# Bias products over 32 rows each, in row groups of TensorE, in an adapter kernel

### What is the reference?

```python
# x: (64, 128, 1024) f32; role: (64,), drawn from {1, 2} of R = 3 roles; H = 1024, K = 512
h = einsum('bsh,bhk->bsk', x, W_down[role]) + b_down[role][:, None, :]
h = gelu(h, approximate=False)
u = einsum('bsk,bkh->bsh', h, W_up[role]) + b_up[role][:, None, :]
y = x + u
mean = y.mean(-1); var = ((y - mean) ** 2).mean(-1)
return (y - mean) * rsqrt(var + 1e-5) * gamma[role][:, None, :] + beta[role][:, None, :]
```

### What was edited?

The biases come as 96 rows of 512: rows 0 to 31 hold b_down, 32 to 63 the first half of b_up, 64 to 95 its second half, nine rows used in each group and the rest zero. `z_rows` and `u_rows` repeat the role's mask in all three groups. Each bias matmul contracts over the 32 rows of its group. The down biases of sequences 3, 6 and 7 come ahead of their products (`start=True`), and so do both up biases of sequence 7; the others stay at the end. The biases are staged in one sequence's row in place of three, a memset goes, and one wait of GpSimd moves two loads later.

```diff
-BIAS_ROWS = R * PARTS
+GROUP = 32
+BIAS_ROWS = 3 * GROUP
...
+    g = p % GROUP
+    c[:, LESS_FIRST] = -(g % PARTS >= 1).astype(np.float32)
+    c[:, LESS_SECOND] = -(g % PARTS >= 2).astype(np.float32)
     c[:, FIRST_ROW:ROLE_ROWS] = p[:, None] == PARTS * np.arange(R)
-    c[:, ROLE_ROWS:CONSTS] = p[:, None] // PARTS == np.arange(R)
+    c[:, ROLE_ROWS:CONSTS] = (g[:, None] // PARTS == np.arange(R)) & (p[:, None] < BIAS_ROWS)
...
-        spare = rows[0:BIAS_ROWS, N - 3:N, :].rearrange("p n h -> p (n h)")
-        bias_in = spare[:, 0:K + H]
-        bias_part = spare[:, K + H:3 * (K + H) // 2].bitcast(BF16)
+        spare = rows[0:BIAS_ROWS, N - 1, :]
+        bias_in = spare[:, 0:K]
+        bias_part = spare[:, K:K + K // 2].bitcast(BF16)
 
...
             pool.memset(bound[:, :], 0.0).then_inc(bias_cleared, 1)
-            pool.memset(bias_rows[:, :].bitcast(F32), 0.0).then_inc(bias_cleared, 1)
...
-            pool.wait_ge(bias_ready, 1)
             load_half(5, X)
             load_half(6, X)
+            pool.wait_ge(bias_ready, 1)
             load_half(7, X)
...
                 dve.wait_ge(second_part, 1)
-                dve.wait_ge(bias_cleared, 2)
                 dve.scalar_tensor_tensor(out=bias_rows[0:BIAS_ROWS, :], in0=bias_part,
                                          scalar=const[0:BIAS_ROWS, LESS_SECOND:LESS_SECOND + 1],
                                          in1=bias_in, op0=ALU.mult, op1=ALU.add).then_inc(bias_ready, 1)
...
-            def add_b_down(s):
+            def group(n):
+                return slice(n * GROUP, (n + 1) * GROUP)
+
+            def b_down(s, first=False):
                 pe.wait_ge(bias_ready, 1)
                 pe.wait_ge(zrow_ready, 1 if s < FLOATS else s)
-                pe.matmul(z_ps[:, s % 2, :], z_rows[:, 0 if s < FLOATS else s, :], bias_rows[:, 0:K],
-                          start=False, stop=True).then_inc(z_done, 1)
+                if first:
+                    pe.wait_ge(h_ready, s - 1)
+                return pe.matmul(z_ps[:, s % 2, :], z_rows[group(0), 0 if s < FLOATS else s, :], bias_rows[group(0), :],
+                                 start=first, stop=True, skip_group_check=True)
+
+            def b_up(s, n, first=False):
+                return pe.matmul(u_ps[:, s % 2, n * BANK:(n + 1) * BANK], u_rows[group(n + 1), s, :],
+                                 bias_rows[group(n + 1), :], start=first, stop=True, skip_group_check=True)
 
             def float_down(s, inserts=()):
 
...
                     if c == 0:
                         pe.wait_ge(xT_loaded[s], DMA)
                     pe.matmul(z_ps[:, s % 2, :], transposed(s)[:, c * P:(c + 1) * P], staged(0, c * K, K),
-                              start=(c == 0), stop=False)
-                add_b_down(s)
+                              start=(c == 0), stop=(c == HC - 1), skip_group_check=True)
+                b_down(s).then_inc(z_done, 1)
 
             def down(s, inserts=()):
+
+                bias_first = s in (SECOND, 6, 7)
+                if bias_first:
+                    b_down(s, True)
                 pe.wait_ge(h_ready, s - 1)
                 pe.wait_ge(xlo_ready, s - FLOATS + 1)
                 for c in range(HC):
...
 
                         pe.wait_ge(wlo_ready, FIRST_PIECE[2] + c // (HC // 2) + 1)
                     for a, w in PASSES:
-                        pe.matmul(z_ps[:, s % 2, :], x16[:, s % 2, a, c * P:(c + 1) * P],
-                                  w_at(rank[s], DOWN, w, c * K, K),
-                                  start=(c == 0 and a == HI and w == HI), stop=False)
-                add_b_down(s)
+                        last = pe.matmul(z_ps[:, s % 2, :], x16[:, s % 2, a, c * P:(c + 1) * P],
+                                         w_at(rank[s], DOWN, w, c * K, K),
+                                         start=(c == 0 and a == HI and w == HI and not bias_first),
+                                         stop=(c == HC - 1 and a == LO), skip_group_check=True)
+                if not bias_first:
+                    last = b_down(s)
+                last.then_inc(z_done, 1)
 
             def up(s, inserts=()):
                 if s >= 2:
                     pe.wait_ge(y_ready, s - 1)
-                pe.wait_ge(hlo_ready, s + 1)
-                last = s == N - 1
 
                 def product(c, a, w, n):
-                    pe.matmul(u_ps[:, s % 2, n * BANK:(n + 1) * BANK], hT[:, s % HTRING, a, c, :],
-                              w_at(rank[s], UP, w, c * H + n * BANK, BANK),
-                              start=(c == 0 and a == HI and w == HI), stop=False)
-
-                def add_b_up(n):
-                    if n == 0:
-                        pe.wait_ge(urow_ready, s + 1)
-                    return pe.matmul(u_ps[:, s % 2, n * BANK:(n + 1) * BANK], u_rows[:, s, :],
-                                     bias_rows[:, K + n * BANK:K + (n + 1) * BANK], start=False, stop=True)
-
-                if last:
+                    last = s == N - 1
+                    return pe.matmul(u_ps[:, s % 2, n * BANK:(n + 1) * BANK], hT[:, s % HTRING, a, c, :],
+                                     w_at(rank[s], UP, w, c * H + n * BANK, BANK),
+                                     start=(c == 0 and a == HI and w == HI and not last),
+                                     stop=(c == KC - 1 and a == LO), skip_group_check=True)
+
+                if s == N - 1:
+                    pe.wait_ge(urow_ready, s + 1)
+                    for n in range(H // BANK):
+                        b_up(s, n, True)
+                    pe.wait_ge(hlo_ready, s + 1)
                     for n in range(H // BANK):
                         for c in range(KC):
                             for a, w in PASSES:
-                                product(c, a, w, n)
-                        add_b_up(n).then_inc(last_u_done, 1)
+                                p = product(c, a, w, n)
+                        p.then_inc(last_u_done, 1)
                     return
+                pe.wait_ge(hlo_ready, s + 1)
                 for c in range(KC):
                     for at, insert, what in inserts:
                         if at == c:
...
                     for a, w in PASSES:
                         for n in range(H // BANK):
                             product(c, a, w, n)
-                add_b_up(0)
-                add_b_up(1).then_inc(u_done, 1)
+                pe.wait_ge(urow_ready, s + 1)
+                b_up(s, 0)
+                b_up(s, 1).then_inc(u_done, 1)
 
...
+    by_group = np.stack([np.asarray(L0_cond_b_down), *np.split(np.asarray(L0_cond_b_up), 2, 1)])
+    biases = np.zeros((H // K + 1, GROUP, K), np.float32)
+    biases[:, 0:R * PARTS] = np.repeat(by_group, PARTS, 1)
+    biases = biases.reshape(BIAS_ROWS, K)
+
...
-        "biases": np.repeat(np.concatenate([np.asarray(L0_cond_b_down), np.asarray(L0_cond_b_up)], 1), PARTS, 0),
+        "biases": biases,
```

More of the change, by code:

```diff
@@ L89, in constants @@
     c[:, HALVES:LESS_FIRST] = np.tile(2 * p[:, None] + np.arange(2), (1, N))
-    c[:, LESS_FIRST] = -(p % PARTS >= 1).astype(np.float32)
-    c[:, LESS_SECOND] = -(p % PARTS >= 2).astype(np.float32)
+    g = p % GROUP
+    c[:, LESS_FIRST] = -(g % PARTS >= 1).astype(np.float32)
+    c[:, LESS_SECOND] = -(g % PARTS >= 2).astype(np.float32)
     c[:, FIRST_ROW:ROLE_ROWS] = p[:, None] == PARTS * np.arange(R)
-    c[:, ROLE_ROWS:CONSTS] = p[:, None] // PARTS == np.arange(R)
+    c[:, ROLE_ROWS:CONSTS] = (g[:, None] // PARTS == np.arange(R)) & (p[:, None] < BIAS_ROWS)
     return c
@@ L99, in adapter @@
     H = x.shape[1] // 2
-    K = biases.shape[1] - H
+    K = biases.shape[1]
     HC, KC = H // P, K // P
@@ L104, in adapter @@
     XRING, HTRING = 6, 3
-    assert x.shape[0] == N * P and K == BANK and H == 2 * BANK and biases.shape == (BIAS_ROWS, K + H)
+    assert x.shape[0] == N * P and K == BANK and H == 2 * BANK and biases.shape == (BIAS_ROWS, K)
     with ExitStack() as ctx:
@@ L118, in adapter @@
         stage = sb("stage", [P, WSIZE], F32)
-        bias_rows = sb("bias_rows", [P, K + H], BF16)
+        bias_rows = sb("bias_rows", [P, K], BF16)
         role_mask = sb("role_mask", [P, R, P], BF16)
@@ L584, in split_biases @@
                 dve.wait_ge(biases_loaded, DMA)
-                dve.tensor_reduce(bmax[0:BIAS_ROWS, :], bias_in[:, 0:K], AX_X, ALU.max,
+                dve.tensor_reduce(bmax[0:BIAS_ROWS, :], bias_in, AX_X, ALU.max,
                                   apply_absolute_value=True).then_inc(bmax_ready, 1)
```

### What does the profiler show before the change?

One profiled execution on the slowest core, in us unless ns is written; L12 is line 12 of the kernel. 1 busy time (PEld: TensorE's weight loads), 2 busy tenths in 40 slices (PEclk: granted clock), 3 DMA queues, 4 the chain that ended last, 5 costly groups with the idle time before them and its releaser, 6 DMA issues.

```text
span 138.7 us, 1624 instructions; the slowest of 8 cores (131.9 to 138.7 us)
## 1 busy us (share of the span) xinstructions
PE 99.7 (72%) x434; PEld 45.2 (33%) x434; DVE 88.8 (64%) x192; ACT 68.1 (49%) x95; POOL 46.5 (34%) x54
## 2 busy tenths in 40 slices
PE   0000395997897998992798999499999999996000
PEld 0000131443333353431343545244444544442000
DVE  0540693148987944069984789656999599359830
ACT  4000632399969966358199995295036132140000
POOL 4057797720077078500000100311011728201730
PEclk9999999999999999999999999999999999999955
DMA  0008899999999999999897100030003330610303
GB/s 4 27 0 236 185 267 344 366 340 314 305 172 180 389 261 320 411 311 162 234 339 267 57 0 0 2 149 5 0 0 151 151 152 6 260 45 0 146 5 151
DMA packets 5355, 23.29 MB, mean 168 GB/s; under 512 B 857, under 2 KB 857, under 8 KB 4194
## 3 DMA queue, kind: packets, MB, share of 16 engines
q0 software_dynamic: 5040, 23.07, 53.3%
q1 hardware_dynamic: 306, 0.11, 0.4%
HBM read 18.98 MB, written 4.19 MB: 167 GB/s over the span
## 4 chain that ended last, share of the span: by engine, by line
PE 33%; DVE 24%; DMA 11%; ACT 11%; issue 9%; another core or an unknown queue 4%; POOL 3%; DVEq 1%; POOLq 1%; SPq 0%; ACTq 0%
PE u_ps L944 19%; PE z_ps L932 10%; DVE weights L650 10%; DMA stage<-w_down,half_at 8%; ACT weights L391 5%; DMA const<-consts 3%; ACT weights L395 2%; DVE hT L701 2%; DVE rows L745 2%; DVE rows L737 2%; PE u_ps L951 2%; POOL stage L281 1%; PE hT_ps L896 1%; ACT x L408 1%
## 5 line engine op out<-in xcount | busy, mean ns | idle before, releaser
L944 PE MATMUL u_ps<-weights,hT 128*128 (+1 forms) x192 | 43.9, 379 | 1.1 <-DVE weights L650 1.1
L932 PE MATMUL z_ps<-weights,x 128*128 (+1 forms) x144 | 32.6, 379 | 3.7 <-DVE x L670 2.6
L915 PE MATMUL z_ps<-stage,xT 128*128 128x512 f32 x32 | 16.4, 655 | 18.0 <-DMA xT<-x,half_row_at 16.3
L944 PEld LDWEIGHTS u_ps<-weights,hT 128*128 128x128 f16 x192 | 18.4, 98 | 22.4 <-issue 1.1
L932 PEld LDWEIGHTS z_ps<-weights,x 128*128 128x128 f16 x144 | 13.9, 98 | 20.1 <-issue 5.4
L307 POOL DMA_INDIRECT out<-rows,row_at x8 | 9.1, 1138 | 31.6 <-DVE rows L745 31.4
L303 POOL TENSOR_TENSOR norm<-norm,minus_half 128x1 f32<-128x1 f32 x8 | 6.4, 804 | 30.0 <-ACT norm L437 29.6
L391 ACT ACTIVATE weights<-stage 128x1024 bf16<-128x1024 f32 (+1 forms) x6 | 8.0, 1333 | 16.5 <-DMA stage<-w_down,quarter_at 14.0
L434 ACT ACTIVATE spread<-rows,moments 128x1024 bf16<-128x1024 f32 x7 | 8.0, 1143 | 15.4 <-DVE moments L713 15.4
L915 PEld LDWEIGHTS z_ps<-stage,xT 128*128 128x128 f32 x32 | 6.2, 207 | 25.6 <-issue 22.1
L745 DVE SCALAR_TENSOR_TENSOR rows<-rows,norm,gamma_beta_at 128x1024 f32<-128x1024 f32 x8 | 10.3, 1284 | 3.1 <-POOL norm L303 2.1
(11 more groups left out here) (101 smaller groups left out, 110.6 us busy)
## 6 DMA issues: line engine op xcount, KB each, us to landing
rows<-x,half_row_at POOLq DMA_INDIRECT x8, 22.3
out<-rows,row_at POOLq DMA_INDIRECT x8, 3.4
xT<-x,half_row_at POOLq DMA_INDIRECT x6, 18.6
rows<-biases SPq DMA_DIRECT2D x1, 54.0 KB
const<-consts SPq DMA_DIRECT2D x1, 47.5 KB, 3.6
stage<-w_down,quarter_at POOLq DMA_INDIRECT x2
weights<-w_up,half_at POOLq DMA_INDIRECT x2, 15.0
weights<-w_down,half_at POOLq DMA_INDIRECT x2, 16.2
```

The source lines that it names most:

```text
L915: pe.matmul(z_ps[:, s % 2, :], transposed(s)[:, c * P:(c + 1) * P], staged(0, c * K, K), start=(c == 0), stop=False)
L932: pe.matmul(z_ps[:, s % 2, :], x16[:, s % 2, a, c * P:(c + 1) * P], w_at(rank[s], DOWN, w, c * K, K), start=(c == 0 and a == HI and w == H ...
L944: pe.matmul(u_ps[:, s % 2, n * BANK:(n + 1) * BANK], hT[:, s % HTRING, a, c, :], w_at(rank[s], UP, w, c * H + n * BANK, BANK), start=(c == ...
```

### What were the times without the change?

| | |
|---|---|
| time, median of 3 | 140.3 us (139.47 to 140.66) |
| the profiled execution | 140.52 us, span of its slowest core (7) 138.7 us |
| spans of cores 0 to 7 | 132.8, 131.9, 133.6, 133.4, 132.4, 138.5, 132.6, 138.7 us |
| granted TensorE clock, mean of core 7 | 0.975 |
| busy on core 7: TensorE, VectorE, ScalarE, GpSimd | 99.7, 88.8, 68.1, 46.5 us |
| bias matmuls on core 7 | 16 of up, 8 of down, 379 ns each as listed |

### What did the forecast say?

Bound in turns: loads, ScalarE and VectorE up to 89 us, then TensorE alone, with bias matmuls on the path. Gains of 1.48 us, less 0.3 us for unhidden weight loads, gave 139.1 us, range 137.9 to 140.4.

### What happened to the run time?

New time over old: 1.0262, so slower.

The changed kernel takes 144.28 us, the median of 4 runs (143.53 to 144.75), against 140.48 us (139.47 to 141.53, 4 runs) for the kernel before on the same chip. The ratio is 1.0262, 95% interval 1.0192 to 1.0331: slower, clear of noise, by about 2.6%. Some executions of every kernel run longer with a lower granted clock on one die; the ratios here leave these out, the medians and ranges do not. The forecast was 139.1 us. The profiled execution took 144.34 us, its slowest core's span is 142.5 us (138.7 us before).

What follows compares the result with a forecast made beforehand.

Steps and rivals of the forecast that it cites:

- the term for the shorter split: Early on VectorE: one pass of 1536 columns, 1.80 us, shrinks to a third; 3.60 us idle follows, so no gain.
- the wait of 5.23 us near 55 us: Wait on cores 5 and 7 that the trace can't name; listed only as a risk that grows with other code.
- its sentence on the other side: Row groups don't overlap, larger transfer delays constants, 5.23 us wait grows: near 142 us; slower by over 1%: 0.09.
- the mechanism: TensorE's bias matmuls after 89 us: if different rows of the array run side by side, a pair costs about one.
- a pair cost 0.22 us: An up product's two bias matmuls, 0.43 us, cost 0.22 us; gives back 0.21 us at up 3 and up 0.
- weight loads between the groups that don't hide: Deduction of 0.3 us from the 1.48 us sum of gains on TensorE.
- at down 6 and down 7: With up 4's and up 5's pairs, the opened down bias uses three groups: 0.64 us become 0.22, 0.42 us twice.
- At the end of up 6: Up 6's pair and up 7's two biases share groups; one bias after the first half goes: 0.22 us.
- the 1.27 us: Late TensorE gains: 0.21 us at up 3, 0.42 us twice at up 4 and 5, 0.22 us at up 6.
- The opened down bias of sequence 6: Down 6 needs its mask at its start, near 97.6 us, and has it at 97.1: no new wait.
- the larger bias transfer: At the start: 197 KB for 54 flies before the weights do; as a risk, it holds up the constants (3.63 us).

Runs made afterwards that it cites:

- the execution of 151.44 us: Kernel before with its four bias-split passes cut to the 512 down-bias columns; its profiled execution, the slowest of 5 runs (median 145.3 us, ratio 1.0282).

### Why was the prediction wrong?

**The main cause.** The change made the four passes that split the biases on VectorE shorter (512 columns for 1536). A gather that GpSimd issued beside them fell from 2.61 to 1.07 us, so the gathers behind it, the second down weights first, were issued near 18.6 us and not near 20.0 us. With them earlier, the semaphore updates of two TensorE matmuls near 26 us arrive 3.7 to 3.8 us late on the slowest core, and with them the sum for VectorE's scale of the first weights, which the chain waits for: it is read at 30.58 us and not at 27.36 us. Shortening those passes alone in the kernel before gave 145.3 us against 140.6 us, ratio 1.028, as large as the change's 1.026, and brought the late update (a wait of 4.4 us on a core with a span of 143.1 us); putting 2 us of pause into GpSimd's queue in the changed kernel took the late update away on every core and left a ratio of 1.011. With the change's matmuls taken out and its early part kept, the kernel still took 143.98 us against 139.94 us. It is GpSimd's time and not VectorE's: with the passes of the changed kernel lengthened by others that kept VectorE busy to 22 us but left the gather at 17.7 us, it took 143.97 us. Over all profiles, the six with that gather at 17.6 to 18.7 us have the late update on two to four cores of one die, and the four with it at 19.5 to 20.3 us on none.

**The step that failed** is the term for the shorter split, put at nothing because VectorE stands idle for 3.60 us behind it; what came with it is the loss of 3.8 us. That VectorE gains nothing was right. But the passes were looked at only as VectorE's own time, and they also set when GpSimd could issue. The gather of 2.61 us among others of 0.94 to 1.40 us stood in GpSimd's timeline before, and was not counted. The Trainium skill, page "SBUF — State Buffer", section "Who interferes with whom", says that VectorE in a two-port mode and GpSimd contend for one pair of ports and the second to issue fully blocks; the trace agrees in the durations: 2.61 us beside the wide passes, 1.05 to 1.07 us without them, and the other way round three masks on VectorE took 2.40 us beside the two fills of the pause and 0.57 us without. Which mode VectorE was in, no trace here shows.

**The nameless wait.** The forecast took the wait of 5.23 us near 55 us as fixed, and feared in its sentence on the other side that it might grow. It stayed (5.27 us); another of its kind came in front of it. Both are late updates of TensorE's semaphores on cores of one die, at times when the DMA engines are busy all the time (share 1.01 in 25 to 31 us; but 1.02 there in the kernel before, without a late update). Moving GpSimd's gathers by 1.5 us decides over the first. What holds an update back is not shown. A hint: on the core with the late updates the trace has only 463 updates of semaphores by DMAs, and 608 or 609 on the four cores of the undelayed die, so records were lost there; core 0 of the same die had 525, and its update near 26 us was in time. The Trainium skill, page "NOTIFIC — the notification-queue block", section 7.1, says that the block that writes such records holds its producers back rather than lose a record inside it. No run here shows that this is the path, and every execution told here was recorded, so whether one without records has the late updates stays open.

**The bias matmuls: the mechanism held, the size did not.** Row groups do run side by side: a pair's matmuls lasted 0.39 us together where they had lasted 0.59 us. But the forecast let a pair cost 0.22 us, so that each gives back 0.21 us, and took off 0.3 us in all for weight loads between the groups that don't hide. Measured from the full product before to the full product after, a pair of 32-row matmuls costs 0.63 us and a pair of 128-row matmuls 0.65 us: the groups' weight loads begin 0.31 us after the last full product and the next full load 0.32 us after them, where 0.22 us is the normal step. So each pair gave 0.02 us and not 0.21 us. What did pay is the down bias that joins a pair that is there anyway, as at down 6 and down 7: there the whole 0.21 us is saved, twice. At the end of up 6, where the forecast saw 0.22 us, its pair and the two biases of up 7 cost 0.85 us together from full product to full product; before, the pair and the bias behind up 7's first half cost 0.86 us. By the updates of the semaphores, the first half of the last product was complete 34.99 us after the transposes of sequence 5 before and 34.55 us after the change: 0.44 us, not the 1.27 us that the forecast counted in this stretch before it took off the 0.3 us. The Trainium skill, page "TensorEngine Tiling (Array Packing)", section "Key Properties", says that changing the tiling mode drains TensorE; the trace agrees, with some 0.1 us lost on either side of the 32-row matmuls.

**And of the 0.44 us only 0.09 us arrived.** VectorE starts the first half of the last result 35.12 us after those transposes before and 35.03 us after. On core 3 its wait ends at 127.69 us and the instruction starts at 128.09 us; before the same gap was 0.05 us. What fills the 0.40 us isn't shown.

**What held.** The opened down bias of sequence 6 found its mask in time; no wait stands ahead of it. That the larger bias transfer flies before the weights and costs nothing held in part: the constants landed after 4.12 us in place of 3.63 us, so the indices came 0.48 us later on the slowest core. Over all cores they came at 6.46 to 6.94 us before and at 6.54 to 7.41 us after; with 27 rows of biases in place of 96 it was 6.44 to 6.85 us. With 192 KB added to the kernel before, the time was 141.0 us against 140.7 us, too close to tell.

**What stays open.** With the pause the changed kernel is 1.1% slower than the kernel before and not equal to it. In its profile the first weight sum is read on core 7 at 28.49 us, in time, but 1.13 us later than before, since the small matmul itself starts at 28.28 us and not at 27.13 us; that time differs by up to 3 us between cores of one kernel, so one profile does not settle it. The constants and the pause's own shape may each hold a part; that wasn't taken apart. Nor is it shown how gathers issued 1.5 us sooner come to delay an update of TensorE.

### What carries over to other kernels?

Before an instruction off the critical path is made shorter, look at who shares a port or a queue with it: in GpSimd's timeline a gather of 2.6 us among gathers of about 1 us says that another engine sets the time of the transfers, and that a change there moves them all. A wait that the trace calls remote in a kernel without remote work deserves one look at the producer's timeline: a matmul issued in time with an update 4 to 5 us later is a cost that no sum over durations holds, and a shift of 1.5 us elsewhere can add a second one. Matmuls in row groups pay when several stand together between full ones; for a pair the two changes between 32 and 128 rows ate the gain (0.63 us for 0.65 us), and a third beside them, in a group of its own, came free.

### What did the runs show of the hardware beside that?

- Semaphore updates of TensorE arrived about 1 to 5 us after the matmul (up to 8.6 us in the execution of 151.44 us), on up to all four cores of one die and none of the other in the same execution. In the profile of the kernel after it was cores 0 to 3, in that of the kernel before cores 4 to 7.
- Where the late update left TensorE with little to do, its clock was granted at half, 1.2 GHz, for 3.4 us on cores 2 and 3 (36.3 to 39.7 us on core 3) and 6.8 us on core 1; 0.54 us more was lost behind it on cores 2 and 3, and 1.55 us on core 1.
- Matmuls in three different row groups, issued one behind the other, start within 0.01 us of each other (92.99 and 93.00 us in the timeline of core 5) and cost no more than two:

```profile
92.99 0.39 PE L912 MATMUL u_ps<-bias_rows,u_rows 32*128 32x512 bf16 x2
93.00 0.39 PE L908 MATMUL z_ps<-bias_rows,z_rows 32*128 32x512 bf16 x1
93.31 0.82 PE L946 MATMUL z_ps<-weights,x 128*128 x3
```

- In one group of runs the chip granted 0.81 of the clock over stretches of 6 to 19 us in the middle of the kernel (cores 0 to 3 with means of 0.91 to 0.92, in the profile of the changed kernel with a pause of GpSimd), and the kernel before, with means of 0.91 to 0.96, still had its median at 140.59 us.
